# The scales of the attention heads: an estimate and three Newton steps on VectorE, or one power on GpSimd

## The chip, the core and the metric

The kernel runs on one core of a Trainium2 chip. A core has several engines, each with its own queue of instructions, which it works off in order, and which wait for each other by semaphores: TensorE (PE in the rows, its weight loads PEld), VectorE (DVE), ScalarE (ACT), GpSimd (POOL) and SyncE (SP, which issues the transfers here). The metric is the device time of one execution in microseconds.

## What is computed

64 images of 3x224x224 become 196 tokens of 256 numbers each (patches of 16x16, one matrix product, plus a bias and a position vector). One block of linear attention with 16 heads of 16 numbers follows, and then a feed-forward part that selects among 2048 input patterns, 1024 process rows and 2048 output patterns by the mean over the tokens. The change is in the attention, in the line that scales each head by the root of its mean square:

```python
def _srms_norm(x, eps=1e-12):
    scale = 1.0 / math.sqrt(x.shape[-1])
    n = jnp.linalg.norm(xf * scale, axis=-1, keepdims=True)
    return (xf / jnp.maximum(n, eps)).astype(dtype)
...
q = jax.nn.relu(proj(Wq)) / scale
k = jax.nn.relu(proj(Wk)) / scale
v = proj(Wv)
u = jax.nn.silu(proj(Wu))
kv = jnp.einsum('bhlk,bhlv->bhkv', k, v)
out = jnp.einsum('bhlk,bhkv->bhlv', q, kv)
out = _srms_norm(out) * u
out = out.transpose(0, 2, 1, 3).reshape(b, l, d)
return jnp.einsum('bld,ed->ble', out, Wo)
```

## The kernel before

The function `tower` works on pairs of images, 32 pairs in all: the first two, then a loop of two pairs a turn, then the last two. Products that must be exact are made from a high and a low part of each operand (`_hi`, `_lo`), in three passes. Every engine runs the same list of steps for a pair, written out by hand: `FIRST` for the first pair, `FINAL` for the last, `ORDER` for the 30 between. A pair's steps lie among the feed-forward products of the pair before (`f0` to `f15`, L604 on TensorE, each followed by ScalarE's gelu L734), and among the patch work of the pairs behind it (`o` turns pixels, `b` splits patches into high and low part, L793 on VectorE):

```python
"kvu0 kvu1 q xt F14 kvu2 o0 kvu3 xs F15 kvu4 o1 kvu5 f0 kv o2 keep f1 f2 heads tok f3 b0 f4 b1 f5 turn_g "
"f6 b2 f7 wo b3 f8 norm turn_h f9 b4 f10 b5 f11 f12 f13"
```

An engine passes over the steps in which it has nothing to do. The stretch that matters runs as follows.

- `heads`: TensorE makes the heads' products (L558). ScalarE squares them (L711). VectorE multiplies them with the gate (L873), sums the squares of each head (L875), and calls `head_scales`: the floor (L857), the bit estimate of the inverse root (L858), three Newton steps of three instructions (L860 to L862), and the product with the tile's own scale (L864). Each of these waits for the one before it by the semaphore `newton_step`. All are on 98 partitions and 64 columns, 4 tiles of tokens by 16 heads. Then VectorE multiplies the gated heads with the scales (L881, one for each image), which raises `g_made`.
- `tok`, `f3` to `f5`: TensorE makes the tokens of the next pair (L484) and three feed-forward products; VectorE makes the low part of h (L800) and of two patches (L793).
- `turn_g`: TensorE waits for `g_made` and turns the result (L570), ScalarE writes its high part (L719), VectorE its low part (L889).
- `wo`: TensorE waits for that low part and makes the output projection (L590). VectorE adds it to h (L911) and takes moments (L915, L805); GpSimd makes the inverse roots of 4 variances in `rstd_of_h2`, with a power (L975) on 98x4.
- `turn_h`: VectorE takes the moments of the next pair's h (L815, L805), and GpSimd makes its inverse roots in `rstd_of_h` (L972 to L986), with a power of the same size.

GpSimd has nothing to do in the loop but these two steps. After the loop the function `route` selects patterns and writes the output; the change doesn't touch it.

Of the kernel before, what the change touches and what calls it, by code (L numbers as in the profile page):

```python
# [21 lines left out]
I32 = mybir.dt.int32  # L22
I16 = mybir.dt.int16
BF16 = mybir.dt.bfloat16
ALU = mybir.AluOpType
# [5 lines left out]
NORM_EPS = 1e-12  # L31
# [4 lines left out]
PAIR = 2  # L36
# [98 lines left out]
def tower(nc, s, w, loaded_pixels, tok_w, tok_b, pos, mats, patterns, h2_dram, x2_dram):  # L135
    with ExitStack() as ctx:
        def sb(name, shape, dt=F32):
            return ctx.enter_context(nc.sbuf_tensor(name, shape, dt))

        def sem(name):  # L140
            return ctx.enter_context(nc.semaphore(name))

        T, D, T2 = s.tile, s.dim, s.ptok
# [4 lines left out]
        HEADS = D // s.head  # L148
# [6 lines left out]
        h = sb("h", [T, PAIR, 2, D])  # L155
# [21 lines left out]
        rstd = sb("rstd", [T, 2, 2 * PAIR])  # L177
        rstd_half = sb("rstd_half", [T, 2 * PAIR])
        rstd_sq = sb("rstd_sq", [T, 2 * PAIR])
        rstd_sq_half = sb("rstd_sq_half", [T, 2 * PAIR])  # L180
        minus_half = sb("minus_half", [T, 2 * PAIR])
        head_sq = sb("head_sq", [T, PAIR, 2 * HEADS])
        newton = sb("newton", [T, PAIR, 2 * HEADS])
        NEWTON_STEPS = 11
        head_scale = sb("head_scale", [T, PAIR, 2 * HEADS])

        gb = [ctx.enter_context(nc.psum_tensor(f"gen{b}", [P, 512], F32)) for b in range(4)]
# [37 lines left out]
        k_v_made, tanh_made, squares_made = sem("k_v_made"), sem("tanh_made"), sem("squares_made")  # L225
        g_high, x2_high, gelu_done = sem("g_high"), sem("x2_high"), sem("gelu_done")

        pixels_turned, newton_step, scale_made = sem("pixels_turned"), sem("newton_step"), sem("scale_made")
        patch_low, h_low, stats_made, moments_made = sem("patch_low"), sem("h_low"), sem("stats_made"), sem("moments_made")
        gate_made, kv_masked, head_sq_made = sem("gate_made"), sem("kv_masked"), sem("head_sq_made")  # L230
        heads_gated, g_made, g_low, h2_made = sem("heads_gated"), sem("g_made"), sem("g_low"), sem("h2_made")
        x2_made, x2_low, sums_kept = sem("x2_made"), sem("x2_low"), sem("sums_kept")

        pool_step, rstd_made, rstd2_made = sem("pool_step"), sem("rstd_made"), sem("rstd2_made")

        def turned_pixels(ks):
# [98 lines left out]
        def run_all(eng, steps):  # L335
            if "start" in steps:
                steps["start"]()
            run_pair(steps, 0, 0, before=0)
            run_pair(steps, 0, 1, before=1)
            with eng.Fori(1, s.quads - 1) as i:  # L340
                for j in range(2):
                    run_pair(steps, i, j)
            for j in range(2):
                run_pair(steps, s.quads - 1, j, after=j == 0, later=False)
            if "f" in steps:
                for n in range(FFN):
                    steps["f"](LAST, 1, n)
            if "keep" in steps:
                steps["keep"](LAST, 1, 0)

        def since(eng, semaphore, value):

            if not isinstance(value, int) or value > 0:
                eng.wait_ge(semaphore, value)

        def apart(eng, semaphore, value, other=None, other_value=0):


            if other is not None:
                since(eng, other, other_value)  # L360
            eng.wait_ge(semaphore, value)
            eng.sem_inc(waited[eng.engine], 1)
# [383 lines left out]
        def _(dve):  # L746
# [95 lines left out]

            def head_scales(p):

                steps = 0
                x, y, xy = (t[:].rearrange("t i h -> t (i h)") for t in (head_sq, head_scale, newton))

                def after(instruction):  # L850
                    nonlocal steps
                    steps += 1
                    instruction.then_inc(newton_step, 1)
                    dve.wait_ge(newton_step, NEWTON_STEPS * p + steps)

                dve.wait_ge(head_sq_made, 2 * p + 2)
                after(dve.tensor_scalar(x, x, 1.0 / s.head, NORM_EPS ** 2, ALU.mult, ALU.max))  # L857
                after(dve.tensor_scalar(y.bitcast(I32), x.bitcast(I32), -0.5, float(0x5F3759DF), ALU.mult, ALU.add))  # L858
                for _ in range(3):
                    after(dve.tensor_tensor(xy, x, y, ALU.mult))  # L860
                    after(dve.scalar_tensor_tensor(xy, xy, -0.5, y, ALU.mult, ALU.mult))
                    after(dve.scalar_tensor_tensor(y, xy, 1.5, y, ALU.add, ALU.mult))  # L862
                by_tile = head_scale[:].rearrange("t i (g h) -> t (i g) h", g=2)
                dve.tensor_tensor(by_tile, by_tile, rstd_sq_half[:].unsqueeze(2).to_broadcast([T, 2 * PAIR, HEADS]),  # L864
                                  ALU.mult).then_inc(scale_made, 1)
                assert steps == NEWTON_STEPS

            def norm_and_gate(i, j, _):
                p = 2 * i + j
# [74 lines left out]
        @block.gpsimd  # L944
        def _(pool):
            STEPS = 4
            pool.memset(w.ident[:], 0.0).then_inc(consts, 1)
            pool.memset(w.head_mask[:], 1.0).then_inc(consts, 1)
            pool.wait_ge(consts, 2)
            pool.affine_select(out=w.ident[:], in_=w.ident[:], compare_op=ALU.not_equal, fill=1.0, base=0,  # L950
                               pattern=[[-1, P]], channel_multiplier=1).then_inc(consts, 1)

            by_head = w.head_mask[:].rearrange("p (h d) -> p h d", d=s.head)
            pool.affine_select(out=by_head, in_=by_head, compare_op=ALU.is_ge, fill=0.0, base=0,
                               pattern=[[-s.head, P // s.head], [0, s.head]],
                               channel_multiplier=1).then_inc(consts, 1)
            pool.wait_ge(consts, 4)
            pool.affine_select(out=by_head, in_=by_head, compare_op=ALU.is_ge, fill=0.0, base=s.head - 1,
                               pattern=[[s.head, P // s.head], [0, s.head]],
                               channel_multiplier=-1).then_inc(consts, 1)  # L960
            pool.memset(kv[:], 0.0).then_inc(kv_cleared, 1)
            pool.memset(minus_half[:], -0.5).then_inc(pool_step, 1)
            pool.wait_ge(pool_step, 1)
            for m in range(2, 4):
                pool.wait_ge(averaged, m + 1)
                for e in range(s.halves):
                    last = pool.tensor_scalar(mat_nat[:, m, e], mat_nat[:, m, e], row_mean[:, m, e:e + 1], None, ALU.add)
                last.then_inc(centred[1], 1)

            def power(p, which, n):  # L970

                pool.tensor_scalar(rstd[:, which], moments[:, which, :, 1], LN_EPS, None,  # L972
                                   ALU.add).then_inc(pool_step, 1)
                pool.wait_ge(pool_step, STEPS * p + n)
                return pool.tensor_tensor(rstd[:, which], rstd[:, which], minus_half[:], ALU.pow)  # L975

            def rstd_of_h(i, j):
                p = 2 * i + j

                apart(pool, moments_made, 2 * p + 1, squares_made, 2 * p)  # L980
                power(p, 0, 2).then_inc(pool_step, 1)
                apart(pool, pool_step, STEPS * p + 3)
                pool.tensor_scalar(rstd_half[:], rstd[:, 0], 0.5, None, ALU.mult)
                pool.tensor_tensor(rstd_sq[:], rstd[:, 0], rstd[:, 0], ALU.mult).then_inc(pool_step, 1)
                apart(pool, pool_step, STEPS * p + 4)
                pool.tensor_scalar(rstd_sq_half[:], rstd_sq[:], 0.5, None, ALU.mult).then_inc(rstd_made, 1)  # L986

            def rstd_of_h2(i, j, _):
                p = 2 * i + j
                apart(pool, moments_made, 2 * p + 2, x2_made, 2 * p)  # L990
                power(p, 1, 5).then_inc(rstd2_made, 1)

            run_all(pool, {
                "start": lambda: rstd_of_h(0, 0), "turn_h": rstd_of_h, "wo": rstd_of_h2,
            })


# [548 lines left out]
def vit_tower_kernel(nc, x, tok_w, tok_b, wq, wk, wv, wu, wo, patterns, process_w, process_v,  # L1546
                     output_w, output_p, pos, search_steps, out):
    s = Shapes(x, tok_w, wq, patterns, process_w, process_v, output_w)
    h2_dram = nc.dram_tensor("h2_dram", [s.images, s.tokens, s.dim], F32, kind="Internal").ap()
    x2_dram = nc.dram_tensor("x2_dram", [2, PAIR * s.tokens, s.dim], F32, kind="Internal").ap()  # L1550
    with ExitStack() as kept:
        with ExitStack() as ctx:
            w = Weights(nc, kept, ctx, s)
            loaded_pixels = Pixels(nc, ctx, s, x)
            tower(nc, s, w, loaded_pixels, tok_w, tok_b, pos, (wq, wk, wv, wu, wo), patterns, h2_dram, x2_dram)
        route(nc, s, w, process_w, process_v, output_w, output_p, search_steps, h2_dram.rearrange("n t d -> (n t) d"),
              out.rearrange("n t d -> (n t) d"))
# [45 lines left out]
```

## Time and profile before

| | |
|---|---|
| median of two runs | 1595.08 us (1594.33 to 1595.83) |
| the profiled execution | 1593.74 us, span 1592.0 us |
| TensorE busy | 1488.7 us, 94% of the span |
| VectorE busy | 980.1 us, 62% |
| ScalarE busy | 921.6 us, 58% |
| GpSimd busy | 121.4 us, 8% |
| mean granted clock of TensorE | 0.966 |

The span is the time from the first to the last instruction of one execution; 1.7 us lie around it. A share of busy time is a mean over stages. The tower runs to about 1370 us of the span, `route` after it. The granted clock is the share of full speed that TensorE was given; it stands at 1.00 (2.4 GHz) or 0.50 (1.2 GHz), and a value between is a mean over a stretch.

### The profile page before, as it was taken

The page shows a single profiled execution, that of the slowest core. Times are in us where ns is not written, and L with a number is a line of the kernel's source. Part 1 is how long each engine was busy: PE and PEld are TensorE (multiplying, and loading weights), DVE is VectorE, ACT ScalarE, POOL GpSimd, SP SyncE. Part 2 cuts the span into 40 slices and gives each one's busy share as a digit, 9 for nine tenths or more (in the row PEclk, how much of TensorE's full clock was granted, in tenths as well). Part 3 has the DMA queues.
Part 4 walks back from the last instruction along what each step waited for, and adds up shares of the span by engine and source line. Part 5 has one row for each costly group of instructions (what it writes and reads, how often), then busy time and mean ns, then how long its engine had stood idle before and what let it go on. Part 6 is the DMA issues. An engine that isn't in the chain of part 4 may idle for free. (4 is left out here: it accounts for less than half of the span.)

```text
span 1592.0 us, 33962 instructions
## 1 busy us (share of the span) xinstructions
PE 1488.7 (94%) x10720; PEld 1393.4 (88%) x10720; DVE 980.1 (62%) x2510; ACT 921.6 (58%) x3299; POOL 121.4 (8%) x246
## 2 busy tenths in 40 slices
PE   8799999999999999999999999999999999876781
PEld 7699999999999999999999999999999998763670
DVE  6766666666666666666666666666666644375576
ACT  5466666666666666666666666666666656660330
POOL 2000000000000000000000000000000000000000
PEclk9899999999999999999999999999999999997785
DMA  8322212222222222222222222222220111267007
GB/s 207 104 66 67 66 57 63 61 56 61 61 65 65 65 65 65 65 65 62 60 61 60 60 60 60 61 65 65 65 65 24 26 26 27 102 232 296 1 2 323
DMA packets 116176, 124.41 MB, mean 78 GB/s; under 512 B 67498, under 2 KB 98594, under 8 KB 115106
## 3 DMA queue, kind: packets, MB, share of 16 engines
q1 hardware_dynamic: 115202, 123.12, 26.3%
q10 hardware_dynamic: 928, 0.69, 0.2%
q8 instruction: 27, 0.44, 0.1%
q14 instruction: 19, 0.16, 0.0%
HBM read 85.61 MB, written 38.13 MB: 78 GB/s over the span
## 5 line engine op out<-in xcount | busy, mean ns | idle before, releaser
L734 ACT ACTIVATE ffn<-ffn 128x196 f32<-128x196 f32 x1024 | 327.7, 320 | 205.9 <-PE ffn L604 205.9
L604 PE MATMUL ffn<-x_t_hi,pat_w_hi 128*128 128x392 f32 x1024 | 358.3, 350 | 1.4 <-DVE x_t_lo L889 1.4
L604 PE MATMUL ffn<-x_t_hi,pat_w_lo 128*128 128x392 f32 x1024 | 348.1, 340 | 0.0
L604 PE MATMUL ffn<-x_t_lo,pat_w_hi 128*128 128x392 f32 x1024 | 347.9, 340 | 0.0
L604 PEld LDWEIGHTS ffn<-x_t_hi,pat_w_hi 128*128 128x128 f32 x1024 | 192.3, 188 | 5.5 <-DVE x_t_lo L889 1.5
L604 PEld LDWEIGHTS ffn<-x_t_lo,pat_w_hi 128*128 128x128 f32 x1024 | 193.3, 189 | 1.2
L734 ACT ACTIVATION_READ_ACCUMULATOR ffn<-ffn 128x1 f32 x1024 | 192.6, 188 | 0.0
L604 PEld LDWEIGHTS ffn<-x_t_hi,pat_w_lo 128*128 128x128 f32 x1024 | 192.4, 188 | 0.0
L532 PE MATMUL gen<-qkvu_w_hi,h_t_hi 128*98 128x512 f32 (+1 forms) x512 | 173.0, 338 | 5.1 <-ACT q_t L683 4.9
L532 PE MATMUL gen<-qkvu_w_hi,h_t_lo 128*98 128x512 f32 (+1 forms) x512 | 172.6, 337 | 0.0
L532 PE MATMUL gen<-qkvu_w_lo,h_t_hi 128*98 128x512 f32 (+1 forms) x512 | 172.5, 337 | 0.0
L793 DVE TENSOR_TENSOR patch_lo<-pixels,patch_hi 128x392 fp32r<-128x392 f32 x192 | 104.0, 557 | 57.9 <-ACT patch_hi L660 57.9
L897 DVE STREAM_TRANSPOSE pat_nat<-pat_nat 128x448 f32<-128x448 f32 x62 | 36.3, 624 | 155.8 <-DMA pat_nat<-x_dram 155.8
L484 PE MATMUL gen<-patch_hi,tok_w_hi 128*128 128x392 f32 x372 | 129.2, 347 | 0.0
L484 PE MATMUL gen<-patch_hi,tok_w_lo 128*128 128x392 f32 x372 | 127.2, 342 | 0.0
L484 PE MATMUL gen<-patch_lo,tok_w_hi 128*128 128x392 f32 x372 | 126.4, 340 | 0.0
L667 ACT ACTIVATE h_t_hi<-gen,bias 128x392 fp32r<-128x392 f32 x64 | 37.6, 588 | 140.4 <-PE gen L484 140.4
L972 POOL TENSOR_SCALAR rstd<-moments 98x4 f32<-98x4 f32 x64 | 21.8, 340 | 1191.1 <-DVE moments L805 1115.5
L787 DVE STREAM_TRANSPOSE pixels<-raw 128x448 f32<-128x448 f32 x192 | 111.6, 621 | 0.9
L660 ACT ACTIVATE patch_hi<-pixels 128x392 fp32r<-128x392 f32 x192 | 99.0, 520 | 5.4 <-DVE pixels L787 5.4
L532 PEld LDWEIGHTS gen<-qkvu_w_hi,h_t_hi 128*98 128x98 f32 x512 | 84.3, 165 | 18.5 <-ACT q_t L683 5.3
L532 PEld LDWEIGHTS gen<-qkvu_w_hi,h_t_lo 128*98 128x98 f32 x512 | 84.0, 164 | 17.1
(218 smaller groups left out, 2807.7 us busy)
## 6 DMA issues: line engine op xcount, KB each, us to landing
raw<-in_x_dram SPq DMA_DIRECT2D x752, 56.0 KB, 2.0
h_dram<-h SPq DMA_DIRECT2D x128, 98.0 KB
x_dram<-shared SPq DMA_DIRECT2D x31, 392.0 KB
pat_nat<-x_dram SPq DMA_DIRECT2D x124, 98.0 KB
process_nat<-ocess_input_weights_dram SPq DMA_DIRECT2D x8, 1024.0 KB, 4.8
process_t<-h_dram SPq DMA_DIRECT2D x8, 896.0 KB, 10.3
out_dram<-process_t SPq DMA_DIRECT2D x8, 896.0 KB, 5.9
h_early<-h_dram SPq DMA_DIRECT2D x4, 896.0 KB, 12.4
```

The lines of the kernel that those rows point to most:

```text
L484: last = pe.matmul(gb[TOK[m]][:, 0:T2], a[:, ks, m * P:(m + 1) * P], b[:, ks], start=n == 0, stop=n == 3 * s.ksubs - 1)
L532: last = pe.matmul(into, a[:, d, tok_cols(img, t)], b[:, d, cols], start=n == 0, stop=n == 3 * s.halves - 1)
L604: last = pe.matmul(fb[f % FFN_BANKS][:, 0:T2], a[:, d, f * P:(f + 1) * P], b[:, d, :], start=n == 0, stop=n == 3 * s.halves - 1)
L660: act.activation(patch_part(patch[0], ks), turned_pixels(ks), ACT.Copy).then_inc(patch_high, 1)
L667: act.activation(h_ts[0][:, m], gb[TOK[m]][:, 0:T2], ACT.Identity, bias=w.bias[:, m:m + 1])
L734: last = act.activation(cols, cols, ACT.Gelu, accum_out=gelu_sum[:, par, at:at + 1])
L787: last = dve.transpose(pixels[:, 2 * c + h], raw[:, slot, h].rearrange("p i w j -> p w i j"))
L793: dve.tensor_tensor(patch_part(patch[1], ks), turned_pixels(ks), view(patch_part(patch[0], ks)), ALU.subtract).then_inc(patch_low, 1)
L897: dve.transpose(x2_t[:, m], x2_runs[:, :, m::2]).then_inc(x2_turned, 1)
L972: pool.tensor_scalar(rstd[:, which], moments[:, which, :, 1], LN_EPS, None, ALU.add).then_inc(pool_step, 1)
```

## The change

`head_scales` leaves VectorE but for the floor. The floor raises a new semaphore, `head_sq_floored`; GpSimd waits for it in a new step of `heads`, raises 98x64 numbers to the power -0.5, waits for that by `scale_step`, multiplies the result with the tile's own scale and raises `scale_made`, for which VectorE waits ahead of L881 as before. The constant `minus_half` becomes 64 columns wide, and `newton` goes. Line numbers of the changed kernel are lower by 1 on TensorE and by up to 20 behind the change.

```diff
             def head_scales(p):
...
-                steps = 0
-                x, y, xy = (t[:].rearrange("t i h -> t (i h)") for t in (head_sq, head_scale, newton))
-
-                def after(instruction):
-                    nonlocal steps
-                    steps += 1
-                    instruction.then_inc(newton_step, 1)
-                    dve.wait_ge(newton_step, NEWTON_STEPS * p + steps)
-
+                x = head_sq[:].rearrange("t i h -> t (i h)")
                 dve.wait_ge(head_sq_made, 2 * p + 2)
-                after(dve.tensor_scalar(x, x, 1.0 / s.head, NORM_EPS ** 2, ALU.mult, ALU.max))
-                after(dve.tensor_scalar(y.bitcast(I32), x.bitcast(I32), -0.5, float(0x5F3759DF), ALU.mult, ALU.add))
-                for _ in range(3):
-                    after(dve.tensor_tensor(xy, x, y, ALU.mult))
-                    after(dve.scalar_tensor_tensor(xy, xy, -0.5, y, ALU.mult, ALU.mult))
-                    after(dve.scalar_tensor_tensor(y, xy, 1.5, y, ALU.add, ALU.mult))
-                by_tile = head_scale[:].rearrange("t i (g h) -> t (i g) h", g=2)
-                dve.tensor_tensor(by_tile, by_tile, rstd_sq_half[:].unsqueeze(2).to_broadcast([T, 2 * PAIR, HEADS]),
-                                  ALU.mult).then_inc(scale_made, 1)
-                assert steps == NEWTON_STEPS
+                dve.tensor_scalar(x, x, 1.0 / s.head, NORM_EPS ** 2, ALU.mult, ALU.max).then_inc(head_sq_floored, 1)
...
-                return pool.tensor_tensor(rstd[:, which], rstd[:, which], minus_half[:], ALU.pow)
+                return pool.tensor_tensor(rstd[:, which], rstd[:, which], minus_half[:, 0:2 * PAIR], ALU.pow)
+
+            def head_scales(i, j, _):
+                p = 2 * i + j
+                x, y = (t[:].rearrange("t i h -> t (i h)") for t in (head_sq, head_scale))
+                apart(pool, head_sq_floored, p + 1)
+                pool.tensor_tensor(y, x, minus_half[:], ALU.pow).then_inc(scale_step, 1)
+                apart(pool, scale_step, p + 1)
+                by_tile = head_scale[:].rearrange("t i (g h) -> t (i g) h", g=2)
+                pool.tensor_tensor(by_tile, by_tile, rstd_sq_half[:].unsqueeze(2).to_broadcast([T, 2 * PAIR, HEADS]),
+                                   ALU.mult).then_inc(scale_made, 1)
...
-                "start": lambda: rstd_of_h(0, 0), "turn_h": rstd_of_h, "wo": rstd_of_h2,
+                "start": lambda: rstd_of_h(0, 0), "turn_h": rstd_of_h, "wo": rstd_of_h2, "heads": head_scales,
```

On VectorE, in the step `heads` of the second pair, these rows stood in the kernel before (in brackets the semaphores that a row waits for); the last three are repeated twice, and then L864 and the two of L881 follow:

```order
L875 TENSOR_REDUCE head_sq<-shared 98x32
L857 TENSOR_SCALAR head_sq<-head_sq 98x64 [waits head_sq_made]
L858 TENSOR_SCALAR head_scale<-head_sq 98x64 [waits newton_step]
L860 TENSOR_TENSOR newton<-head_sq,head_scale 98x64 [waits newton_step]
L861 SCALAR_TENSOR_TENSOR newton<-newton,head_scale 98x64 [waits newton_step]
L862 SCALAR_TENSOR_TENSOR head_scale<-newton,head_scale 98x64 [waits newton_step]
```

At the same place stands in the changed kernel (L855 is what L875 was, L846 the floor, L861 the products with the scales, L799 the low part of h, L792 that of the patches, L869 that of g):

```order
L855 TENSOR_REDUCE head_sq<-shared 98x32
L846 TENSOR_SCALAR head_sq<-head_sq 98x64 [waits head_sq_made]
L861 TENSOR_TENSOR shared<-shared,head_scale 98x512 [waits scale_made,heads_gated]
L861 TENSOR_TENSOR shared<-shared,head_scale 98x512
L799 TENSOR_TENSOR h_t_lo<-h_t,h_t_hi 128x392 [waits h_t_made] x2
L792 TENSOR_TENSOR patch_lo<-pixels,patch_hi 128x392 [waits patch_high] x2
L869 TENSOR_TENSOR g_t_lo<-gen,g_t_hi 128x392 [waits g_high] x2
```

Nothing of VectorE's own stands now between the floor and the products with the scales, and these wait for `scale_made`, which another engine raises.

On GpSimd, at the top of the loop's body, a pair had these rows before (register instructions and those that only wait are among them):

```order
L361 REGISTER_ALU [waits x2_made]
L972 TENSOR_SCALAR rstd<-moments 98x4 [waits moments_made]
L974 ISA
L975 TENSOR_TENSOR rstd<-rstd,minus_half 98x4 [waits pool_step]
L354 ISA
L361 REGISTER_ALU [waits squares_made]
```

And now:

```order
L961 TENSOR_TENSOR head_scale<-head_sq,minus_half 98x64 [waits head_sq_floored]
L964 TENSOR_TENSOR head_scale<-head_scale,rstd_sq_half 98x64 [waits scale_step]
L353 REGISTER_ALU
L360 REGISTER_ALU [waits x2_made]
L952 TENSOR_SCALAR rstd<-moments 98x4 [waits moments_made]
L954 ISA
L955 TENSOR_TENSOR rstd<-rstd,minus_half 98x4 [waits pool_step]
```

The two new rows stand ahead of the pair's other work on GpSimd, and they are the only ones there with 64 columns.

## Rows read from the trace of the kernel before

**Rows 1.** The page's first part: busy us, share of the span, instructions.
```profile
PE 1488.7 (94%) x10720; PEld 1393.4 (88%) x10720; DVE 980.1 (62%) x2510; ACT 921.6 (58%) x3299; POOL 121.4 (8%) x246
```

**Rows 2.** Busy time by stretch, 400 us in the loop, with the view's columns.
```profile
core 0: us, PE busy (x) PEld busy (x) DVE busy (x) ACT busy (x) POOL busy (x), PEclk, DMA share, GB/s
400.00:800.00 400.00, 400.00 (x2704) 379.70 (x2703) 246.67 (x627) 248.83 (x934) 34.25 (x68) 1.00 0.23 64
```

**Rows 3.** Timeline of VectorE, one pair, and 1337 us: start, duration, line, operation, releaser.
```profile
796.22 0.20 DVE L857 TENSOR_SCALAR head_sq<-head_sq 98x64 f32<-98x64 f32 x1
...
799.35 1.29 DVE L881 TENSOR_TENSOR shared<-shared,head_scale 98x512 f32<-98x512 f32 x2
800.56 1.20 DVE L800 TENSOR_TENSOR h_t_lo<-h_t,h_t_hi 128x392 fp32r<-128x392 f32 x2
802.37 0.57 DVE L793 TENSOR_TENSOR patch_lo<-pixels,patch_hi 128x392 fp32r<-128x392 f32 x1 [0.61 <-ACT patch_hi L660]
...
810.66 0.38 DVE L805 BATCH_NORM_AGGREGATE moments<-stats 98x2 f32<-98x6 f32 x4 [0.16 <-DVE stats L915]
...
812.73 1.38 DVE L925 TENSOR_SCALAR shared<-h,moments,rstd 98x256 f32<-98x256 f32 x4 [1.24 <-POOL rstd L975]
...
1337.48 1.29 DVE L881 TENSOR_TENSOR shared<-shared,head_scale 98x512 f32<-98x512 f32 x2
```

**Rows 4.** Timeline of TensorE in the same pair.
```profile
802.91 0.34 PE L604 MATMUL ffn<-x_t_hi,pat_w_lo 128*128 128x392 f32 x1
803.09 0.84 PE L570 MATMUL gen<-ident,shared 98*128 98x98 f32 x8
...
805.93 0.28 PE L590 MATMUL gen<-wo_w_hi,g_t_hi 128*98 128x256 f32 x1
```

**Rows 5.** Timeline of TensorE at five of its waits, in brackets wait and releaser.
```profile
54.49 0.89 PE L570 MATMUL gen<-ident,shared 98*128 98x98 f32 x8 [0.44 <-DVE shared L881]
...
74.83 0.53 PE L532 MATMUL gen<-qkvu_w_hi,h_t_hi 128*98 128x256 f32 x1 [4.93 <-ACT q_t L683]
...
1338.83 0.89 PE L570 MATMUL gen<-ident,shared 98*128 98x98 f32 x8 [0.69 <-DVE shared L881]
...
1377.65 0.59 PE L1203 MATMUL rt<-chosen_t,image_sum 128*128 128x64 bf16 x8 [4.47 <-DVE chosen_t L1433]
...
1465.10 2.26 PE L1212 MATMUL rp<-ident 128*128 128x128 f32 x9 [13.23 <-DVE left L1510]
```

**Rows 6.** Instructions on head_scale: who of TensorE waited for them, us, times.
```profile
  PE gen L570: 1.1, 2
```

**Rows 7.** Timeline of GpSimd in that pair.
```profile
811.23 0.34 POOL L972 TENSOR_SCALAR rstd<-moments 98x4 f32<-98x4 f32 x1 [33.89 <-DVE moments L805]
811.65 1.04 POOL L975 TENSOR_TENSOR rstd<-rstd,minus_half 98x4 f32<-98x4 f32 x1
...
816.61 1.20 POOL L975 TENSOR_TENSOR rstd<-rstd,minus_half 98x4 f32<-98x4 f32 x1
818.01 0.24 POOL L983 TENSOR_SCALAR rstd_half<-rstd 98x4 f32<-98x4 f32 x1 [0.20 <-POOL rstd L975]
```

**Rows 8.** Three lines of GpSimd, all instances: ns shortest/median/longest, first and last start.
```profile
L975 POOL TENSOR_TENSOR rstd<-rstd,minus_half x64: 1036/1041/1442, 29.0 to 1348.4; 98x4 f32<-98x4 f32 x64
...
L984 POOL TENSOR_TENSOR rstd_sq<-rstd x32: 197/198/200, 30.5 to 1315.4; 98x4 f32<-98x4 f32 x32
...
L1173 POOL TENSOR_TENSOR tie_share<-other_half,same_image x1: 453/453/453, 1373.9 to 1373.9; 128x128 f32<-128x128 f32 x1
```

**Rows 9.** Busy time by stretch, after three of the waits in rows 5.
```profile
74.00:79.00 5.00, 4.17 (x17) 3.74 (x18) 1.48 (x3) 2.00 (x6) 0.00 (x0) 0.54 0.11 23
1377.00:1383.00 6.00, 5.35 (x75) 5.31 (x76) 3.43 (x15) 4.40 (x7) 0.00 (x0) 0.54 0.38 158
...
1465.00:1472.00 7.00, 6.90 (x35) 6.93 (x36) 6.69 (x15) 0.00 (x0) 0.00 (x0) 0.55 0.43 176
```

More of the change, by code:

```diff
@@ L180, in tower @@
         rstd_sq_half = sb("rstd_sq_half", [T, 2 * PAIR])
-        minus_half = sb("minus_half", [T, 2 * PAIR])
+        minus_half = sb("minus_half", [T, 2 * PAIR * HEADS])
         head_sq = sb("head_sq", [T, PAIR, 2 * HEADS])
-        newton = sb("newton", [T, PAIR, 2 * HEADS])
-        NEWTON_STEPS = 11
         head_scale = sb("head_scale", [T, PAIR, 2 * HEADS])
@@ L226, in tower @@
         g_high, x2_high, gelu_done = sem("g_high"), sem("x2_high"), sem("gelu_done")
-        pixels_turned, newton_step, scale_made = sem("pixels_turned"), sem("newton_step"), sem("scale_made")
+        pixels_turned, head_sq_floored, scale_made = sem("pixels_turned"), sem("head_sq_floored"), sem("scale_made")
         patch_low, h_low, stats_made, moments_made = sem("patch_low"), sem("h_low"), sem("stats_made"), sem("moments_made")
@@ L232, in tower @@
         x2_made, x2_low, sums_kept = sem("x2_made"), sem("x2_low"), sem("sums_kept")
+        scale_step = sem("scale_step")
         pool_step, rstd_made, rstd2_made = sem("pool_step"), sem("rstd_made"), sem("rstd2_made")
```

## The prediction

> **What bounds the kernel now.** I first read the shares by engine: TensorE is busy for 94% of the span, VectorE for 62%, GpSimd for 8% [rows 1]. That is an average, so the busy times by stretch come next: in the middle of the loop TensorE is busy for all 400 us of 400, at the full granted clock, while VectorE works 247 us of them [rows 2]. The reader is to see that in the loop nothing but TensorE sets the time: what VectorE saves there is worth nothing, and every microsecond by which TensorE is made to wait is added whole, because it has no idle time in which to make it up.
>
> So the question is how late the heads' scales may be. The third view is the timeline of VectorE in one pair of images [rows 3] beside that of TensorE [rows 4]. The floor (L857) starts at 796.22 us and the product with the scales (L881) at 799.35: **3.13 us** for the piece that the change rewrites. The two products end at 799.35 + 1.29 = 800.64. TensorE begins to turn their result (L570) only at 803.09, straight out of the feed-forward products. With a hand-over of 0.06 us (at the last pair the products end at 1338.77, TensorE starts at 1338.83 [rows 3, 5]) the **slack is 803.09 - 800.64 - 0.06 = 2.39 us**. Only the first and the last pair have none: there TensorE already waits 0.44 and 0.69 us [rows 5], and in the whole trace these two are the only waits of L570 on the products [rows 6], so the 30 pairs between all have some slack; I take that of this pair for each.
>
> **What the change removes.** From VectorE, ten of Newton's instructions and the product with the tile's scale; the floor stays. Between the floor's end (796.42) and L881 (799.35) lie 2.93 us, 32 times 94 us of VectorE's time in all. Off the path in 30 pairs, this is worth nothing by itself.
>
> **What it adds.** A round trip to GpSimd that VectorE waits out. VectorE runs in order, so behind that wait stand both products of L881, the low part of h (L800), the low parts of two patches (L793) and then the low part of g (L889), for which TensorE's output projection (L590) waits. On GpSimd the new step stands ahead of the two steps that it already had in each pair; those start some 15 us after the floor (811.23 against 796.22 [rows 3, 7]), so in today's times neither queues behind the other. No DMA is added or moved. The parts, with X for the power on 98x64:
> - the floor 0.20 [rows 3];
> - from VectorE to GpSimd 0.19: the moments end at 810.66 + 0.38 = 811.04, GpSimd starts at 811.23 [rows 3, 7];
> - the power, X;
> - between the two GpSimd steps 0.20, the idle time ahead of L983, which waits for a power in the same way [rows 7];
> - the product on 98x64: 4 columns took 0.198 us and 128 columns 0.453 [rows 8], so 2.06 ns for each further column and 0.198 + 60 x 0.00206 = 0.32 us;
> - back to VectorE 0.04: a power ends at 811.65 + 1.04 = 812.69, L925 starts at 812.73 [rows 3, 7].
>
> From the floor's start to L881 this is X + 0.95 us, against 3.13 now. **VectorE comes later by X - 2.18 us, and TensorE waits X - 2.18 - 2.39 = X - 4.57 us** in each of the 30 pairs with slack, X - 2.18 in the first and the last.
>
> **What X is.** The trace has the power on 4 columns only: 1.041 us (median of 64), where a product on 4 columns takes 0.198 [rows 8]. So the power itself costs 0.843 us, and the trace does not tell how much of that is paid per column and how much once. Bounds: if everything beyond the first four columns goes at the product's 2.06 ns, X = 1.04 + 0.12 = 1.16 us; if the whole 1.041 us grows sixteenfold, 16.7 us. I take the part in between that charges the power to its columns and the rest once: 0.843 / 4 = 0.211 us a column, **X = 0.198 + 64 x 0.211 = 13.7 us**. My reason is the row itself: a power is some long sequence of arithmetic on each number, and nothing in the row points to a start-up of 0.8 us that the other GpSimd operations of 0.2 us lack. The 1.20 us of the power at 816.61 [rows 7] stands beside VectorE work and not in the new place, where VectorE is idle; I leave it out.
>
> Here the trace and the Trainium skill differ. Its page "GPSIMD Engine Reference", section "Performance versus the Vector engine", gives about 2.6 cycles per element for an ordinary operation with two inputs at 1.2 GHz, an estimate of 0.13 us for 60 further columns. The product's 2.06 ns a column agrees with it; the power's row, with 0.84 us above the product for the same four columns, does not look like such an operation. By the Trainium skill's figure the time would stay at 1593 us, by the row it becomes what follows.
>
> **What the clock adds.** A wait of 9 us also costs afterwards. After TensorE's waits of 4.93, 4.47 and 13.23 us [rows 5] the granted clock stands at 0.50 of full speed, the 1.2 GHz level, for a while [rows 9]. The stretch 74 to 79 us has a mean of 0.54, so 2 x 0.46 x 5 = 4.6 us of it are at the low level, 3.8 of them after TensorE resumes at 74.83. The same reckoning gives 4.9 us for 1377 to 1383 and 6.2 us for 1465 to 1472. Work at half speed loses half of that: 1.9 to 3.1 us a wait, and I take 2.5. It covers one thing: after a wait VectorE has 1.20 + 2 x 0.57 = 2.3 us queued ahead of L889, so that L590 could be late by about 0.6 us; but TensorE's work between L570 and L590, 805.93 - 803.09 = 2.84 us now, then takes over 5 us.
>
> **The sum.** In the loop 13.7 - 4.57 = 9.1 us of wait and 2.5 of clock, 11.6 x 30 = 349 us. The first and last pair: 11.5 + 2.5 = 14.0 each, 28 us. Together 377 us on the profiled execution's own 1593.7: **1971 us** (the median of the two runs shown, 1595.1, is 1.3 us above that execution).
>
> **The rivals.**
> 1. *The power costs its 0.84 us once (not slower).* X = 1.16 us, so the scales are ready 1.0 us earlier than now, nobody waits, and TensorE gains only at the two end pairs, at most 0.44 + 0.69 us: **1593 us**. For it: the product's row, and that four columns can't tell. Against it: the size of the start-up that it needs. It decides as long as TensorE waits less than 1 us a pair, that is up to X = 5.6. The Trainium skill's figure lies at this end.
> 2. *Half of the 0.84 us is a start-up.* X = 0.198 + 0.42 + 64 x 0.105 = 7.3 us; waits of 2.8 us in 30 pairs and 5.2 in two, 94 us, and with the clock falling each time 80 us more (32 x 2.5): 1688 to 1768, say **1730 us**. For it: the trace allows any split. Against: there is no row that shows one.
> 3. *The power is linear and the clock holds.* TensorE's weight loads or the shortness of the wait keep it up: 30 x 9.1 + 2 x 11.5 = 296 us, **1890 us**. Against it: every wait in rows 5 above 4 us cost the clock.
> 4. *The step moves no wait at all and the kernel is faster.* VectorE's 94 us would have to reach the end, and with TensorE busy for all of the loop only the end pairs can give, about 1 us. That the change does not do what it says is excluded by the order of the rows above.
>
> **Chances and range.** Forecast (linear, clock falls) 0.51, rival 3 0.11, rival 2 and other splits 0.18, rival 1 0.19, faster 0.01. A difference of 2%, 32 us, is about what a measurement of this kernel can tell from no change; so faster 0.01, within 2% 0.19, slower 0.80. For 8 in 10 the range must take in the splits, down to where a slowdown starts, 1595 + 32 = 1627. At the top stands the whole 1.041 us times sixteen with the dearest clock: 30 x (12.1 + 3.1) + 2 x (14.5 + 3.1) = 491, so 2085. The likeliest case by itself spans 1890 to 2085.
>
> **What would show it.** The power's row on 98x64: near 13.7 us if the columns are charged, near 1.2 if not. TensorE's waits: L570 on the products of L881, 32 of them and 9 us each. The granted clock: a stretch at 0.50 after each. VectorE: idle for about X + 0.7 us ahead of the first L881 of a pair, with GpSimd's product as releaser. The pairs should then follow each other at intervals 11.6 us longer than now. The prediction falls if X is below 5.6 us; it is off in size by 32 us for each microsecond of X, and by 80 us if the clock holds.

## The result, and the profile after

| | before | after |
|---|---|---|
| median | 1595.08 us | **1865.76 us** (1865.50 to 1866.01) |
| ratio | | 1.1696, interval 1.1667 to 1.1724 |
| profiled execution, span | 1593.74, 1592.0 us | 1865.50, 1863.8 us |
| VectorE busy | 980.1 us | 890.7 us |
| mean granted clock of TensorE | 0.966 | 0.907 |

The change made the kernel 17% slower, by 271.8 us between the two profiled executions (1865.5 - 1593.7). The first part of the page answers to [rows 1]:

```profile
PE 1565.0 (84%) x10720; PEld 1459.6 (78%) x10720; DVE 890.7 (48%) x2158; ACT 930.6 (50%) x3299; POOL 469.3 (25%) x310
```

VectorE lost 89 us of work and GpSimd gained 348. TensorE has the same 10720 instructions as before, and is busy for 76.3 us longer with them (1565.0 against 1488.7): they ran at a lower clock. The rest is waiting. Of the groups on GpSimd, by line (count, then busy us, mean ns, idle time ahead), these two are new, and L955 is what L975 was in [rows 8]:

```profile
L961 POOL TENSOR_TENSOR head_scale<-head_sq,minus_half 98x64 f32<-98x64 f32 x32 | 338.5, 10579 | 615.2 <-DVE head_sq L846 615.2
L955 POOL TENSOR_TENSOR rstd<-rstd,minus_half 98x4 f32<-98x4 f32 x64 | 71.6, 1118 | 5.3
...
L964 POOL TENSOR_TENSOR head_scale<-head_scale,rstd_sq_half 98x64 f32<-98x64 f32 x32 | 9.4, 293 | 5.7 <-POOL head_scale L961 5.7
```

The power on 98x64 takes 10.58 us. The list of waits (who waited for whom: us in total, times, longest) shows what hangs on it:

```profile
DVE shared L861 <- POOL head_scale L964: 362.8, 32, 11.3
...
PE gen L569 <- DVE shared L861: 195.5, 32, 9.1
```

VectorE waits 11.3 us in each pair, TensorE 195.5 us in all 32, where it had waited 1.1 us in two [rows 6]. Waits and lower clock together are 195.5 - 1.1 + 76.3 = 270.7 of the 271.8 us. One pair on VectorE, then on GpSimd, then the wait of the pair before on TensorE (timelines: start, duration, wait in brackets):

```profile
947.00 0.20 DVE L846 TENSOR_SCALAR head_sq<-head_sq 98x64 f32<-98x64 f32 x1
958.53 1.30 DVE L861 TENSOR_TENSOR shared<-shared,head_scale 98x512 f32<-98x512 f32 x2 [11.34 <-POOL head_scale L964]
```

```profile
947.38 10.58 POOL L961 TENSOR_TENSOR head_scale<-head_sq,minus_half 98x64 f32<-98x64 f32 x1 [19.26 <-DVE head_sq L846]
958.13 0.29 POOL L964 TENSOR_TENSOR head_scale<-head_scale,rstd_sq_half 98x64 f32<-98x64 f32 x1 [0.18 <-POOL head_scale L961]
```

```profile
909.88 1.57 PE L569 MATMUL gen<-ident,shared 98*128 98x98 f32 x8 [5.92 <-DVE shared L861]
```

From the floor's start to the products it is 958.53 - 947.00 = 11.53 us, where it was 3.13 [rows 3]. The turning of the heads takes 1.57 us after the wait, and took 0.84 [rows 4]. The busy times by stretch (columns as in [rows 2]) say why: ten pairs of the loop at a mean clock of 0.93, and the 7 us around the end of one wait at 0.55.

```profile
500.00:1000.00 500.00, 440.76 (x2820) 417.45 (x2819) 228.39 (x540) 264.35 (x983) 147.53 (x91) 0.93 0.20 52
```

```profile
909.00:916.00 7.00, 6.12 (x27) 6.08 (x28) 4.17 (x9) 2.75 (x10) 0.00 (x0) 0.55 0.00 0
```

### The profile page after: what moved, and what is told of

Its sections match the earlier page's. It is cut to its first block and busy times, and to the rows that moved or that the text cites. A ratio compares the mean times of both kernels' runs of the same rounds, so it can differ in the third digit from the quotient of the medians.

```text
span 1863.8 us, 33458 instructions
## 1 busy us (share of the span) xinstructions
PE 1565.0 (84%) x10720; PEld 1459.6 (78%) x10720; DVE 890.7 (48%) x2158; ACT 930.6 (50%) x3299; POOL 469.3 (25%) x310
## 5 line engine op out<-in xcount | busy, mean ns | idle before, releaser
L961 POOL TENSOR_TENSOR head_scale<-head_sq,minus_half 98x64 f32<-98x64 f32 x32 | 338.5, 10579 | 615.2 <-DVE head_sq L846 615.2
L603 PE MATMUL ffn<-x_t_hi,pat_w_hi 128*128 128x392 f32 x1024 | 379.4, 370 | 1.3 <-DVE x_t_lo L869 1.3
L603 PE MATMUL ffn<-x_t_lo,pat_w_hi 128*128 128x392 f32 x1024 | 366.6, 358 | 0.0
L603 PE MATMUL ffn<-x_t_hi,pat_w_lo 128*128 128x392 f32 x1024 | 365.1, 357 | 0.0
L569 PE MATMUL gen<-ident,shared 98*128 98x98 f32 x264 | 51.2, 374 | 195.5 <-DVE shared L861 195.5
L861 DVE TENSOR_TENSOR shared<-shared,head_scale 98x512 f32<-98x512 f32 x64 | 41.4, 688 | 362.8 <-POOL head_scale L964 362.8
L603 PEld LDWEIGHTS ffn<-x_t_hi,pat_w_hi 128*128 128x128 f32 x1024 | 207.9, 203 | 5.5 <-DVE x_t_lo L869 1.5
L603 PEld LDWEIGHTS ffn<-x_t_lo,pat_w_hi 128*128 128x128 f32 x1024 | 208.0, 203 | 1.2
L569 PEld LDWEIGHTS gen<-ident,shared 98*128 98x128 f32 x264 | 41.7, 223 | 205.8 <-issue 174.9
L531 PE MATMUL gen<-qkvu_w_hi,h_t_hi 128*98 128x512 f32 (+1 forms) x512 | 173.2, 338 | 5.2 <-ACT q_t L682 5.0
L531 PE MATMUL gen<-qkvu_w_lo,h_t_hi 128*98 128x512 f32 (+1 forms) x512 | 172.8, 337 | 0.0
L531 PE MATMUL gen<-qkvu_w_hi,h_t_lo 128*98 128x512 f32 (+1 forms) x512 | 172.7, 337 | 0.0
L718 ACT ACTIVATE g_t_hi<-gen 128x392 fp32r<-128x392 f32 x64 | 31.9, 498 | 202.2 <-PE gen L569 199.2
L792 DVE TENSOR_TENSOR patch_lo<-pixels,patch_hi 128x392 fp32r<-128x392 f32 x192 | 100.7, 552 | 64.2 <-ACT patch_hi L659 64.2
```

Source lines behind the costliest of these rows:

```text
L531: last = pe.matmul(into, a[:, d, tok_cols(img, t)], b[:, d, cols], start=n == 0, stop=n == 3 * s.halves - 1)
L569: last = pe.transpose(gb[banks[m]][:, tok_cols(img, t)], columns(work[:, img, t], m), w.ident[0:T, 0:T])
L603: last = pe.matmul(fb[f % FFN_BANKS][:, 0:T2], a[:, d, f * P:(f + 1) * P], b[:, d, :], start=n == 0, stop=n == 3 * s.halves - 1)
L718: act.activation(dst[:, m], gb[banks[m]][:, 0:T2], ACT.Copy).then_inc(made, 1)
L792: dve.tensor_tensor(patch_part(patch[1], ks), turned_pixels(ks), view(patch_part(patch[0], ks)), ALU.subtract).then_inc(patch_low, 1)
L861: dve.tensor_tensor(work[:, img].rearrange("p t (h d) -> p (t h) d", d=s.head), gate[:, img].rearrange("p t (h d) -> p (t h) d", d=s.head) ...
```

## Experiments: what the power costs by itself

Two points, 4 and 64 columns, don't tell a line from steps, and the longer wait could have had other causes: values, the hand-over, the queue. The first run leaves Newton where it was and puts powers beside it.

```diff
+            WIDTHS = (1, 2, 4, 8, 16, 32, 64)
+            def rstd_and_probe(i, j):
+                rstd_of_h(i, j)
...
+                for n, width in enumerate(WIDTHS):
+                    apart(pool, probed, len(WIDTHS) * p + n + 1)
+                    pool.tensor_tensor(probe_out[:, 0:width], probe_in[:, 0:width], probe_half[:, 0:width],
+                                       ALU.pow).then_inc(probed, 1)
```

> The kernel before, with Newton's steps on VectorE, and beside it seven powers on GpSimd for each pair, on 1, 2, 4, 8, 16, 32 and 64 columns of a constant, written to a tile that nobody reads. They stand behind the pair's last GpSimd step, where GpSimd has some 34 us free. Theory (a power is charged by the column, with a start-up; the harm of the change is the wait alone): the two points 4 columns 1.041 us and 64 columns 10.578 us give 0.405 + 0.159 x columns, so 0.56, 0.72, 1.04, 1.68, 2.95, 5.49 and 10.58 us, and the time stays at 1595 us, within 0.3%. Rival 1 (the power takes steps, or depends on the values): the durations leave that line. Rival 2 (a long power disturbs VectorE's reads): VectorE's instructions are longer beside it, and the time rises by more than 1%.

Measured: 1594.38 us, ratio 0.9997 (0.9987 to 1.0007). The groups of GpSimd:

```profile
L1008 POOL TENSOR_TENSOR probe_out<-probe_in,probe_half 98x64 f32<-98x64 f32 x31 | 327.1, 10552 | 5.5 <-POOL probe_out L1008 5.5
L1008 POOL TENSOR_TENSOR probe_out<-probe_in,probe_half 98x32 f32<-98x32 f32 x31 | 168.3, 5430 | 5.5 <-POOL probe_out L1008 5.5
L1008 POOL TENSOR_TENSOR probe_out<-probe_in,probe_half 98x16 f32<-98x16 f32 x31 | 90.0, 2902 | 5.5 <-POOL probe_out L1008 5.5
...
L1008 POOL TENSOR_TENSOR probe_out<-probe_in,probe_half 98x4 f32<-98x4 f32 x31 | 31.3, 1009 | 5.5 <-POOL probe_out L1008 5.5
...
L1008 POOL TENSOR_TENSOR probe_out<-probe_in,probe_half 98x1 f32<-98x1 f32 x31 | 17.9, 577 | 0.0
```

From 1 to 64 columns it is (10.552 - 0.577) / 63 = 0.158 us a column and 0.42 us once, and the widths between lie on that line within 0.06. On 64 columns a constant and the kernel's own numbers take the same (10.552 and 10.579 us). And 23 us of powers a pair cost nothing where nobody waits for them. VectorE is busy for 980.6 us, before for 980.1. One power on 64 columns and two rows of VectorE that fall inside it:

```profile
833.84 10.55 POOL L1008 TENSOR_TENSOR probe_out<-probe_in,probe_half 98x64 f32<-98x64 f32 x1 [0.18 <-POOL probe_out L1008]
```

```profile
840.16 0.22 DVE L865 SCALAR_TENSOR_TENSOR newton<-newton,head_scale 98x64 f32<-98x64 f32 x1
...
842.57 1.29 DVE L885 TENSOR_TENSOR shared<-shared,head_scale 98x512 f32<-98x512 f32 x2
```

They take what they took without a power beside them (0.22 us for the Newton step, 1.29 for the products [rows 3]). So neither the work on GpSimd nor its neighbourhood to VectorE does harm, only the wait. The opposite run keeps the wait and takes the power out:

```diff
-                pool.tensor_tensor(y, x, minus_half[:], ALU.pow).then_inc(scale_step, 1)
+                pool.tensor_tensor(y, x, minus_half[:], ALU.mult).then_inc(scale_step, 1)
```

> The changed kernel with one word changed: GpSimd multiplies the 98x64 numbers with -0.5 where it raised them to that power. The root is left out, so the output is another; the round trip from VectorE to GpSimd and back stays, with all its waits. Theory (the power's duration is the whole loss): X falls to about 0.32 us, the scales come 1.9 us earlier than Newton's, no L569 waits but none or little at the first and last pair, and the time is 1593 to 1595 us. Rival (the hand-over itself, or the queue on GpSimd, costs): several us a pair stay, 1650 us or more.

Measured: 1595.66 us, ratio 1.0001 (0.9992 to 1.0011). The group of the new line now reads

```profile
L961 POOL TENSOR_TENSOR head_scale<-head_sq,minus_half 98x64 f32<-98x64 f32 x32 | 10.3, 323 | 615.6 <-DVE head_sq L846 615.6
```

TensorE waits for the scales in no pair. So the round trip to GpSimd is free, as long as what is done there takes 0.32 us. The whole loss hangs on the power's 10.58.

## Experiments: how much of it is hidden, and when the clock falls

Three runs raise only some of the columns to the power (16, 32, 48) and multiply the others; the diff is that of 16.

```diff
-                pool.tensor_tensor(y, x, minus_half[:], ALU.pow).then_inc(scale_step, 1)
+                pool.tensor_tensor(y[:, 0:16], x[:, 0:16], minus_half[:, 0:16], ALU.pow)
+                pool.tensor_tensor(y[:, 16:], x[:, 16:], minus_half[:, 16:], ALU.mult).then_inc(scale_step, 1)
```

> The changed kernel with the power on the first 16 of the 64 columns and a product on the other 48 (the root is left out there). Theory (slack of 4.57 us in X, line 0.405 + 0.159 x columns): X = 2.95 + 0.29 = 3.24 us, under 4.57, so no wait in the 30 inner pairs; 1.1 us more at the first and the last pair; 1595 to 1598 us. Rival (a start-up is the larger part of the 10.58 us): X stays near 10 and the time near 1866. Rival (there is no slack; each us of growth counts): 32 x 1.1 = 34 us more, 1629.

> The changed kernel with the power on 32 of the 64 columns and a product on the other 32 (the root is left out there). Theory: X = 5.49 + 0.26 = 5.75 us, so TensorE waits 1.18 us in 30 pairs and 3.57 in two, 42 us: 1637 us if the clock holds at so short a wait. If the clock falls after these too, 2.4 us more in each pair: 1715. Rival (no slack): 32 x 3.57 = 114 us, 1709 with the clock at 1.00 throughout; the waits of L569 tell these two apart.

> The changed kernel with the power on 48 of the 64 columns and a product on the other 16 (the root is left out there). Theory: X = 8.04 + 0.22 = 8.26 us, so TensorE waits 3.69 us in 30 pairs and 6.08 in two, 123 us: 1718 us with the clock at 1.00 throughout, 1795 if it falls after each wait and costs 2.4 us. The two ends lie 77 us apart, and the granted clock tells which.

Measured: 1600.56 us (ratio 1.0029, 1.0018 to 1.0040), 1640.78 us (1.0291, 1.0273 to 1.0310) and 1801.8 us (1.1295, 1.1262 to 1.1327). The waits of L569 in the three, from the lists of waits, one fence for each kernel:

```profile
PE gen L569 <- DVE shared L861: 3.1, 2, 1.7
```

```profile
PE gen L569 <- DVE shared L861: 39.0, 32, 4.2
```

```profile
PE gen L569 <- DVE shared L861: 120.6, 32, 6.7
```

With 16 columns the scales are later than Newton's, and still none of the inner 30 pairs waits: the slack is there. In the middle of the loop TensorE is busy without a gap (columns as in [rows 2]):

```profile
500.00:1000.00 500.00, 500.00 (x3400) 475.20 (x3400) 277.14 (x650) 313.76 (x1182) 84.39 (x120) 1.00 0.24 62
```

The median lies 2.6 us above the range that was expected; single runs lie between 1596.7 and 1602.2. The two end pairs' waits explain 2.0 us (3.1 against 1.1 [rows 6]) of the 8.2 by which the profiled execution is longer than that of before. Another 2.0 us lie ahead of the first pair's heads, whose products start at 46.65 us where they started at 44.67, and the rest lies behind the last of these waits. Where those parts come from is not shown.

With 32 columns every pair waits, 39.0 us in all; expected were 42, and a time of 1637. With no slack it would have been 114. With 48 columns it is 120.6 us, where 123 were expected. In the inner pairs whose waits are shown here and above, X (the power and the product of the remaining columns) is 5.72, 8.27 and 10.58 us and the wait 1.03, 3.59 and 5.92. The three doses are one line with a corner, X - 4.7, and the corner is within 0.1 us of the 4.57 that [rows 3, 4] gave.

They also part the clock from the wait. Ten pairs with 48 columns, and the same stretch with 32 (TensorE is busy for 488.64 of the 500 us; the rest is waiting):

```profile
500.00:1000.00 500.00, 464.15 (x2955) 438.81 (x2954) 240.52 (x574) 277.96 (x1036) 124.45 (x107) 0.93 0.22 55
```

```profile
500.00:1000.00 500.00, 488.64 (x3284) 460.88 (x3283) 265.55 (x628) 305.75 (x1145) 112.41 (x116) 1.00 0.24 62
```

One inner wait of each, from TensorE's timelines, 48 columns first:

```profile
825.49 1.57 PE L569 MATMUL gen<-ident,shared 98*128 98x98 f32 x8 [3.59 <-DVE shared L861]
```

```profile
831.60 0.89 PE L569 MATMUL gen<-ident,shared 98*128 98x98 f32 x8 [1.03 <-DVE shared L861]
```

After waits of about 1.0 us the granted clock stays at 1.00, and L569 takes 0.89 us; after waits of 3.6 us it falls, and L569 takes 1.57. That is why 16 columns more, from 32 to 48, cost 161 us, of which only 120.6 - 39.0 = 82 are waiting; TensorE's busy time grows by the other 78 (1498.5 to 1576.1). With 48 columns 1795 us were expected if the clock falls after each wait, and 1718 if it holds.

The length of a wait does not decide this alone. In the last pair with 16 columns the clock holds behind a wait of 1.65 us and falls, 15 us later, behind one of 1.34. The two waits on TensorE, and a stretch behind each:

```profile
1342.83 0.89 PE L569 MATMUL gen<-ident,shared 98*128 98x98 f32 x8 [1.65 <-DVE shared L861]
...
1357.43 0.45 PE L603 MATMUL ffn<-x_t_hi,pat_w_hi 128*128 128x392 f32 x1 [1.34 <-DVE x_t_lo L869]
```

```profile
1344.00:1345.00 1.00, 1.00 (x7) 1.00 (x6) 0.99 (x2) 0.52 (x2) 0.00 (x0) 1.00 0.00 0
...
1358.00:1360.00 2.00, 2.00 (x9) 2.00 (x8) 0.00 (x0) 0.75 (x4) 0.00 (x0) 0.55 0.00 0
```

## Experiments: is the rest the clock?

The 76 us that are not waiting were put down to the clock by TensorE's busy time. If that is so, they go when TensorE has something to do while it waits, though that is useless work.

```diff
                 is_last = isinstance(p, int) and p == s.pairs - 1
+                if not is_last:
+                    pe.wait_ge(h_t_made, 2 * p + 4)
+                    for _ in range(44):
+                        pe.matmul(gb[TOK[0]][:, 0:P], w.ident[:], w.ident[:], start=True, stop=True)
                 turn_tokens(p, g_made, g_turned, TOK, None if is_last else h_t_made, whole_columns)
```

> The changed kernel with 44 products of the unit matrix with itself (128x128, some 0.11 us each, 4.8 us) on TensorE ahead of L569 in every pair but the last, into a bank that L569 overwrites. The wait for the scales stays as long as it was, but TensorE stands idle for little over 1 us of it. Theory (of the 272 us lost, 195 are waits and 77 the low clock behind them): the clock stays at 1.00 and the time falls to about 1789 us, though TensorE does more. Rival (the 77 us are a backlog on VectorE and ScalarE behind the wait): 1866 us or more.

Measured: 1907.14 us, ratio 1.1955 (1.1920 to 1.1990). This run missed its aim: I had counted one instruction of 0.11 us for a product, and each takes two, so that 44 of them last 9.9 us and are themselves longer than the wait. It settles nothing by its time. With half of them:

> As the run before it that kept TensorE busy, with 22 products instead of 44: there each product took two instructions and 44 of them 9.9 us, more than the wait of 6.0, so that run lengthened each pair by the products themselves. 22 take 4.95 us and leave about 1 us of standing idle. Theory (77 of the 272 us lost are the low clock behind the waits): the clock stays at 1.00 in the loop, L569 still starts when the scales come, and the time falls under that of the changed kernel: 1595 + 30 x 6.0 + 8.4 + 10.9 = 1794 us. Rival (those 77 us are a backlog on VectorE and ScalarE behind the wait): 1866 us, at a clock of 1.00.

Measured: 1798.55 us, ratio 1.1282 (1.1249 to 1.1315), that is 67 us faster than the changed kernel, with 31 x 22 useless products more. TensorE's timeline in one pair, and the busy times of ten:

```profile
917.59 5.07 PE L580 MATMUL gen<-ident 128*128 128x128 f32 x44
...
923.68 0.89 PE L569 MATMUL gen<-ident,shared 98*128 98x98 f32 x8 [1.02 <-DVE shared L865]
```

```profile
500.00:1000.00 500.00, 489.83 (x3409) 465.67 (x3408) 242.32 (x577) 276.07 (x1036) 147.82 (x97) 1.00 0.21 55
```

L569 starts when the scales come, not earlier; it idles for 1.02 us only, the clock stays at 1.00, and it takes 0.89 us and not 1.57. A backlog on VectorE or ScalarE would have stayed. Without the 157.3 us of the products TensorE is busy for 1494.9 us, 6.2 more than in the kernel before, where the changed kernel had 76.3 more. So 70 of the 76 us are shown to be the clock. The products and the waits behind them last 200.2 us together (157.3 + 42.9), 4.7 more than the waits of the changed kernel alone. Where the 6.2 us lie is left open; the last pair, which has no products, still waits its 9.1 us.

## An experiment on the order: can the power be hidden?

The wait could also be covered by work that is needed: more feed-forward products between the tokens and the turning of the heads.

```diff
-        LATE = 2
+        LATE = 1
...
-            "kvu0 kvu1 q xt F14 kvu2 o0 kvu3 xs F15 kvu4 o1 kvu5 f0 kv o2 keep f1 f2 heads tok f3 b0 f4 b1 f5 turn_g "
-            "f6 b2 f7 wo b3 f8 norm turn_h f9 b4 f10 b5 f11 f12 f13")
+            "kvu0 kvu1 q xt kvu2 o0 kvu3 xs F15 kvu4 o1 kvu5 f0 kv o2 keep f1 heads tok f2 b0 f3 b1 f4 f5 f6 f7 f8 f9 "
+            "f10 turn_g f11 b2 f12 wo b3 f13 norm turn_h f14 b4 b5")
```

The last pair's list drops `F14` in the same way; that line is not shown.

> The changed kernel with the full power and another order of the 30 inner pairs: nine feed-forward products, f2 to f10, stand between the tokens and the turning of the heads, where three stood, and one late product (F15) ahead of f0, where two stood. Theory (the power can be hidden behind other work of TensorE, but the chain from the projection through the transfer of x2 to f0 has only about 0.9 us of slack itself and loses 5.4): L569 waits no more, since 2.39 + 6.4 us of slack cover the 8.4, but f0 waits about 4.5 us in each pair for x_t_lo: 1595 + 22 + 30 x 4.5 = 1752 us, or some 75 more with the low clock. Rival (the order has room on every side): L569 and f0 both wait not at all, about 1620 us.

Measured: 1805.49 us, ratio 1.1318 (1.1285 to 1.1351). From TensorE's list of waits:

```profile
PE gen L531 <- ACT q_t L682: 122.3, 31, 4.9
...
PE gen L569 <- DVE shared L861: 17.9, 2, 9.0
```

L569 waits no more but at the two end pairs, as expected. But 122 us of wait came up elsewhere, and not where I had put them: not f0 but the third product for keys, values and gates (L531) waits, for q_t. ScalarE's timeline has the reason. The keys of the new pair wait for GpSimd's roots of the new h, and q_t stands behind them in ScalarE's order:

```profile
944.62 0.38 ACT L692 ACTIVATE shared<-gen 98x256 f32<-98x256 f32 x1 [5.38 <-POOL rstd_sq_half L976]
...
945.25 0.39 ACT L692 ACTIVATE shared<-gen 98x256 f32<-98x256 f32 x1
...
945.87 0.90 ACT L682 ACTIVATE q_t<-gen 128x392 f32<-128x392 f32 x2
```

The products that now cover the power had covered those roots before. This order moves the wait to another place; whether some other order has room for both is left open. It was not needed to decide: in the kernel before, TensorE has no idle time in the loop, so hiding the power could at best bring back its time.

## Why the prediction was right, and in one term wrong

**What bounds the kernel.** Right: in the run with a product for the power VectorE works 78.5 us less than before (901.6 against 980.1) and the time is the same, and in the changed kernel TensorE's waits are in the time with their full length.

**The round trip.** Right to 0.1 us: the prediction's X + 0.95 us from floor to products is 10.58 + 0.95 = 11.53, and 11.53 was measured. That it fits so closely is in part luck, as small errors cancel: the product on 98x64 took 0.29 us where 0.32 were reckoned, and the way back to VectorE 0.11 where 0.04 were. The Trainium skill's page "GPSIMD Engine Reference", section "Performance versus the Vector engine", gives about 2.6 cycles an element, at 1.2 GHz an estimate of 2.2 ns a column. For a product this case agrees, 2.1 ns a column from 0.198 us on 4 columns [rows 8] to 0.323 on 64 in the run without the power; for the power it does not, with 158 ns a column, and there the prediction rightly went by the row.

**The slack of 2.39 us.** Right within 0.1 us, and for all 30 pairs: the doses of 16 and 32 columns stand on either side of its corner.

**X, the power on 98x64.** This is the term that was mis-sized: 13.7 us were taken, 10.58 measured. The step that failed is the one that charged the whole 0.843 us above a product to the four columns. The run beside Newton shows 0.158 us a column, not 0.211, and 0.42 us once, some 0.2 us more than a short product takes. The reason given there, that no row points to a start-up beyond that of other operations, was weak: a start-up of 0.2 us on 4 columns is a quarter of the price, and multiplied by 16 it became 3.1 us a pair.

**The clock.** Right in kind and size: 2.5 us a pair were taken, and 76.3 / 32 = 2.4 came. The prediction read 3.8 to 6.2 us at the low level behind a wait; here it is 2 x 0.45 x 7 = 6.3 us in the stretch from 909 to 916, 5.4 of them after TensorE resumes at 909.88.

**The sum.** With X = 10.58 the same sum gives 30 x (6.0 + 2.5) + 2 x (8.4 + 2.5) = 277 us, 1871; measured 1866. Forecast was 1971, so the loss was put at 377 us where it is 272, and nearly all of the difference is the 3.1 us of X in 32 pairs, 99 us.

**The rivals.** A power paid once (rival 1) is refuted by its row, and a faster kernel (rival 4) by the time. Rival 2, a split with half of the price as a start-up, was the right kind with too large a start-up (X = 7.3): the truth lies between it and the forecast. A clock that holds (rival 3) is refuted at this wait, though it holds at waits of 1 us in each pair.

## What to carry to other kernels

Work moved off a busy engine is worth only what the bounding engine waited for it, and costs whatever the new place takes beyond the slack: read the slack from the two timelines, write the new path as X plus its hand-overs, and the loss is a line with a corner. One short row of an operation doesn't give its price per column; a price that is multiplied by 16 wants two widths, or a range that takes in both splits. And a wait on TensorE can be paid twice, once as the wait and again at the low clock behind it: here 3.6 and 5.9 us in each pair were, 1.0 us was not.

## What was not expected of the hardware

- GpSimd's power is slow and even: 0.42 us and 0.158 us for each column on 98 partitions, for a constant as for varied numbers on 64 columns. On 4 columns the kernel's own power took 1.04 to 1.44 us and the constant 1.01; the cause of that spread is not shown. VectorE makes the inverse root, by the estimate and three Newton steps, and the product with the tile's scale in 2.9 us for 64 columns, where GpSimd takes 11.0 (947.38 to 958.42).
- Long powers on GpSimd beside a working VectorE cost neither of them anything: 23 us of them a pair, at a ratio of 0.9997, and VectorE's instructions with two inputs inside such a power as long as before.
- TensorE's clock held at 1.00 through waits of about 1.0 us in every pair and fell behind waits of 3.6 us (mean 0.93), so that 16 columns more cost twice their wait. The length alone doesn't decide: near the end of the run with 16 columns it held behind 1.65 us and fell behind 1.34.
